# Output tiles' moments on ScalarE, and every second residual sum on VectorE straight from PSUM

## What was changed

ScalarE makes the output tiles' moments: one activation with a running sum, a scaling to minus the mean, and one square with that as bias, whose sum is the variance; GpSimd scales that sum and adds the epsilon ahead of its power. VectorE's moments and the joins are gone. Gating of odd tiles is written back into the PSUM bank of the projection, and VectorE adds the input from there, one slot later and inside the next pass; GpSimd keeps the adds of the even tiles. Output slots begin one pass earlier (FIRST), gating follows six slots behind (LAG), and the turning and projecting of a tile pair stands one round later on TensorE and ScalarE.

```diff
-FIRST = WOVEN * NP - 3
+FIRST = WOVEN * NP - 4
-LAG = 5
+LAG = 6
+        def by_vector(n):
+            return n % 2 == 1
@@ GpSimd
             def out_scales(q):
                 lo, hi = NORMS[q]
-                pool.wait_ge(s_fv, q + 1)
+                pool.wait_ge(s_fv, hi)
+                pool.tensor_scalar(var[:, lo:hi], var[:, lo:hi], 1.0 / D, EPS, ALU.mult, ALU.add).then_inc(s_fe, 1)
+                pool.wait_ge(s_fe, q + 1)
                 pool.tensor_tensor(rstd[:, lo:hi], var[:, lo:hi], neghalf[:, lo:hi], ALU.pow).then_inc(s_fr, hi - lo)
...
-                        if s == (hi if hi < NT - 1 else LATE + 1) and hi < NT:
+                        if s == (hi + 1 if hi < NT - 1 else LATE + 1) and hi < NT:
                             out_scales(q)
-                    if s > LAG:
+                    if s > LAG and not by_vector(s - LAG - 1):
                         sum_up(s - LAG - 1)
@@ ScalarE
+            def out_moments(lo, hi):
+                for n in range(lo, hi):
+                    act.wait_ge(s_fl[n % SL], 16 * (n // SL + 1))
+                    act.wait_ge(s_fv, n - 1) if n >= 2 else None
+                    act.activation(ojunk[:, n % 2, :], f_on[:, n % FR, :], ACT.Copy, accum_out=osum[:, n:n + 1]).then_inc(s_os, 1)
+                act.wait_ge(s_os, hi)
+                act.activation(onm[:, lo:hi], osum[:, lo:hi], ACT.Copy, scale=-1.0 / D).then_inc(s_onm, hi - lo)
+                act.wait_ge(s_onm, hi)
+                for n in range(lo, hi):
+                    act.activation(ojunk[:, n % 2, :], f_on[:, n % FR, :], ACT.Square, bias=onm[:, n:n + 1],
+                                   accum_out=var[:, n:n + 1]).then_inc(s_fv, 1)
...
             for j in range(NT // 2):
                 normed(j)
-                if j > 0:
-                    out_turned(2 * j - 2, 2 * j)
-                    turned_back(j - 1)
                 if j + 1 < NT // 2:
                     moments(j + 1)
...
+                if j > 1:
+                    out_turned(2 * j - 4, 2 * j - 2)
+                if j > 0:
+                    turned_back(j - 1)
                 silu_g(j)
+                if j < NT // 2 - 1:
+                    out_moments(2 * j, 2 * j + 2)
             turned_back(NT // 2 - 1)
+            out_turned(NT - 4, NT - 2)
             for n in range(NT - 2, NT):
                 out_turned(n, n + 1)
+                out_moments(n, n + 1)
@@ TensorE
                 if n >= 4:
-                    pe.wait_ge(s_sgm, n - 1 if n == NT - 1 else n // 2 * 2 - 2)
+                    before = (n + 1) // 2 - 1 if n == NT - 1 else n // 2 - 1
+                    pe.wait_ge(s_gp, 2 * before)
+                    pe.wait_ge(s_rd, before)
@@ VectorE
-            def out_stats(n):
-                dve.wait_ge(s_fl[n % SL], 16 * (n // SL + 1))
-                dve.bn_stats(stats[:, n, :], f_on[:, n % FR, :]).then_inc(s_fb, 1)
-
-            def out_spread(q):
-...
             def gated(n):
...
+                if by_vector(n):
+                    dve.scalar_tensor_tensor(out=projected(n), in0=projected(n), scalar=rstd[:, n:n + 1],
+                                             in1=x_acc[:, n, 0:D], op0=ALU.mult, op1=ALU.mult).then_inc(s_gp, 1)
+                    return
...
+            def added(n):
+                dve.wait_ge(s_gp, n + 1)
+                dve.wait_ge(s_xl[n % SL], 16 * (n // SL + 1))
+                dve.tensor_tensor(fx[:, n % SL, :], projected(n), fx[:, n % SL, :], ALU.add).then_inc(s_rd, 1)
@@ two_shared_steps, after the first sum_row
+                if out_tile is not None and LAG < out_tile <= NT - 2 + LAG and by_vector(out_tile - LAG - 1):
+                    added(out_tile - LAG - 1)
@@ after the second product's outer multiply
-                if out_tile is not None and (out_tile < NT - 2 or out_tile == LATE):
-                    out_stats(min(out_tile, NT - 2))
@@ after gated
-                for q, (lo, hi) in enumerate(NORMS):
-                    if out_tile is not None and hi < NT and out_tile == (hi - 1 if hi < NT - 1 else LATE):
-                        out_spread(q)
@@ after the last pass
-            for n in range(OUTS - LAG, NT - 1):
-                gated(n)
-            out_stats(NT - 1)
-            out_spread(len(NORMS) - 1)
-            gated(NT - 1)
+            for n in range(OUTS - LAG - 1, NT):
+                if n >= OUTS - LAG:
+                    gated(n)
+                if by_vector(n):
+                    added(n)
```

More of the change, by code:

```diff
@@ L141, in build @@
         ysum = sb("ysum", [P, NT])
+        osum = nmean
+        onm = shift
         ynm = sb("ynm", [P, NT])
@@ L176, in build @@
         o5 = (FR + 2 * SL) * D
+        o6 = o5 + 4 * D
+        ojunk = work[:, o6:o6 + 2 * D].rearrange("p (u d) -> p u d", u=2)
         oTs = work[:, o5:o5 + 4 * D].rearrange("p (u h c t) -> p u h c t", u=2, h=2, c=KC)
@@ L257, in build @@
         s_fl = [sem(f"s_fl{n}") for n in range(SL)]
-        s_fb = sem("s_fb")
-        s_fs = sem("s_fs")
+        s_os = sem("s_os")
+        s_onm = sem("s_onm")
         s_fv = sem("s_fv")
+        s_fe = sem("s_fe")
         s_fr = sem("s_fr")
@@ L266, in build @@
         s_s = sem("s_s")
-        s_sgm = sem("s_sgm")
+        s_gp = sem("s_gp")
+        s_rd = sem("s_rd")
         s_xl = [sem(f"s_xl{n}") for n in range(SL)]
@@ L413, in fetch @@
                 if n >= SL:
-                    sp.wait_ge(s_fb, n - SL + 1)
+                    sp.wait_ge(s_fv, n - SL + 1)
                 sp.dma_start(f_on[:, n % FR, :], o_r[n]).then_inc(s_fl[n % SL], 16)
@@ L422, in store @@
             def store(n):
-                sp.wait_ge(s_res, n + 1)
+                if by_vector(n):
+                    sp.wait_ge(s_rd, n // 2 + 1)
+                else:
+                    sp.wait_ge(s_res, n // 2 + 1)
                 sp.dma_start(out_v[n], fx[:, n % SL, :]).then_inc(s_out[n % SL], 16)
@@ L571, in sum_up @@
                 pool.wait_ge(s_xl[n % SL], 16 * (n // SL + 1))
-                pool.wait_ge(s_sgm, n + 1)
+                pool.wait_ge(s_gp, n + 1)
                 pool.tensor_tensor(fx[:, n % SL, :], fx[:, n % SL, :], f_sg[:, n % SL, :], ALU.add).then_inc(s_res, 1)
@@ L625, in _ @@
                     out_scales(len(NORMS) - 1)
-                sum_up(n)
+                if not by_vector(n):
+                    sum_up(n)
         @block.scalar
@@ L792, in turned_back @@
                 act.wait_ge(s_gB, j + 1)
-                act.activation(x_acc[:, 2 * j:2 * j + 2, 0:D], psB[0][:, :].rearrange("p (n d) -> p n d", n=2), ACT.Copy,
-                               scale=float(D) ** 0.5).then_inc(s_g2, 2)
+                act.activation(x_acc[:, 2 * j:2 * j + 2, 0:D], psB[0][:, :].rearrange("p (n d) -> p n d", n=2), ACT.Copy).then_inc(s_g2, 2)
             def out_turned(lo, hi):
@@ L974, in _ @@
                     turn_back(j - 1)
-                    for n in (2 * j - 2, 2 * j - 1):
+                if j > 1:
+                    for n in (2 * j - 4, 2 * j - 3):
                         out_turn(n)
@@ L979, in _ @@
                     add_experts(j + 2)
-                if j > 0:
-                    for n in (2 * j - 2, 2 * j - 1):
+                if j > 1:
+                    for n in (2 * j - 4, 2 * j - 3):
                         project_out(n)
             turn_back(NT // 2 - 1)
+            for n in (NT - 4, NT - 3):
+                out_turn(n)
+            for n in (NT - 4, NT - 3):
+                project_out(n)
             for n in range(NT - 2, NT):
@@ L1141, in gated @@
                 dve.wait_ge(s_fr, n + 1)
+                if by_vector(n):
+                    dve.scalar_tensor_tensor(out=projected(n), in0=projected(n), scalar=rstd[:, n:n + 1],
+                                             in1=x_acc[:, n, 0:D], op0=ALU.mult, op1=ALU.mult).then_inc(s_gp, 1)
+                    return
                 if n >= SL:
-                    dve.wait_ge(s_res, n - SL + 1)
+                    dve.wait_ge(s_res, (n - SL) // 2 + 1)
                 dve.scalar_tensor_tensor(out=f_sg[:, n % SL, :], in0=projected(n), scalar=rstd[:, n:n + 1],
-                                         in1=x_acc[:, n, 0:D], op0=ALU.mult, op1=ALU.mult).then_inc(s_sgm, 1)
+                                         in1=x_acc[:, n, 0:D], op0=ALU.mult, op1=ALU.mult).then_inc(s_gp, 1)
+            def added(n):
+                dve.wait_ge(s_gp, n + 1)
+                dve.wait_ge(s_xl[n % SL], 16 * (n // SL + 1))
+                dve.tensor_tensor(fx[:, n % SL, :], projected(n), fx[:, n % SL, :], ALU.add).then_inc(s_rd, 1)
             def center_weight():
```

## The computation

```python
xn = layernorm(x)
# s: a gated delta-rule recurrence, 16 heads of 16, over 512 time steps
def step(S, inp):                       # S: b, h, 16, 16
    qt, kt, vt, at, gkt = inp
    S = S * exp(gkt)[..., None]
    sab = einsum('bhk,bhkv->bhv', at, S)
    S = S + kt[..., None] * (sab[..., None, :] + vt[..., None, :])
    return S, einsum('bhk,bhkv->bhv', qt, S)
o = scan(step, 0, ...)                  # b, n, 256
o = o * sigmoid(xn @ Wog1 @ Wog2)
mu = o.mean(-1); var = ((o - mu) ** 2).mean(-1)
s = ((o - mu) * rsqrt(var + 1e-5) * norm_w) @ Wo
# g: silu of the layernorm of a top-2-of-8 expert FFN (256 -> 1024 -> 256, gelu)
g = silu(layernorm(sum_e cw[:, e] * ffn_e(xn)) * gamma + beta)
out = x + s * g
```

## Where the time went without the edit

| | |
|---|---|
| median of three runs | 1216.42 us |
| profiled execution | 1215.06 us, span 1213.3 us |
| VectorE busy over the span | 1125.2 us (93%) |
| GpSimd / ScalarE / TensorE busy | 933.9 / 378.4 / 922.0 us |
| first tile's moments on VectorE | at 1027.7 us |
| last read of the recurrence on VectorE ends | at about 1195.8 us |
| 1060 to 1100 us: VectorE / GpSimd / ScalarE busy | 39.48 / 35.37 / 20.25 of 40 us |

### Profiler output for the unedited kernel

One profiled execution on the slowest core, in us unless ns is written; L12 is line 12 of the kernel. 1 busy time (PEld: TensorE's weight loads), 2 busy tenths in 40 slices (PEclk: granted clock), 3 DMA queues, 4 the chain that ended last, 5 costly groups with the idle time before them and its releaser, 6 DMA issues.

```text
span 1213.3 us, 17295 instructions
## 1 busy us (share of the span) xinstructions
PE 922.0 (76%) x3777; PEld 681.2 (56%) x3778; DVE 1125.2 (93%) x3457; ACT 378.4 (31%) x968; POOL 933.9 (77%) x918
## 2 busy tenths in 40 slices
PE   5888888310009899999999999999999993666651
PEld 2343433100007688888888778888788882555540
DVE  3789999999999999999999999999999999999994
ACT  3444545300003233333222233322233321544440
POOL 3766766538771888888888888888888888888983
PEclk9798998655558999999999999999999996788885
DMA  5565666464324566666666666666666635546221
GB/s 164 170 226 183 186 206 192 141 196 143 103 90 126 161 203 204 192 189 195 204 193 185 181 203 190 185 201 203 183 186 190 204 91 164 139 136 172 80 68 49
DMA packets 238034, 202.59 MB, mean 167 GB/s; under 512 B 140401, under 2 KB 216017, under 8 KB 237969
## 3 DMA queue, kind: packets, MB, share of 16 engines
q1 hardware_dynamic: 160930, 82.81, 25.9%
q10 hardware_dynamic: 70224, 100.49, 24.9%
q0 software_dynamic: 6816, 18.69, 4.6%
HBM read 139.42 MB, written 62.54 MB: 166 GB/s over the span
## 4 chain that ended last, share of the span: by engine, by line
PE 48%; DVE 25%; POOL 10%; issue 7%; DMA 6%; SPq 3%; ACT 0%; DVEq 0%; ACTq 0%; POOLq 0%
PE psF L909 22%; PE psA L897 21%; POOL xs_d L509 6%; PE psF L911 4%; DVE obh L1193 3%; DMA rec_d<-work 3%; DMA work<-xs_d 2%; SPq L345 2%; DVE ubuf L1209 2%; POOL prod_a L320 1%; PE psT L885 1%; DVE prod_a L1204 1%; DVE work L1027 1%; DVE psB L1246 1%; DVE ubuf L1251 1%
## 5 line engine op out<-in xcount | busy, mean ns | idle before, releaser
L320 POOL TENSOR_TENSOR prod_a<-state,rbh 128x512 f32<-128x512 f32 x200 | 254.3, 1271 | 103.7 <-DVE state L1264 78.2
L909 PE MATMUL psF<-wts,work 128*128 128x256 f32 x1248 | 290.1, 386 | 1.9 <-ACT work L716 1.0
L897 PE MATMUL psA<-xT,wts 128*128 128x256 f32 x1248 | 282.6, 385 | 0.8 <-ACT xT L710 0.8
L897 PEld LDWEIGHTS psA<-xT,wts 128*128 128x128 f32 x1248 | 235.5, 191 | 45.2 <-issue 13.8
L909 PEld LDWEIGHTS psF<-wts,work 128*128 128x128 f32 x1248 | 231.9, 191 | 47.5 <-issue 16.1
L337 POOL TENSOR_TENSOR prod_q<-state,rbh 128x512 f32<-128x512 f32 x175 | 221.9, 1268 | 0.0
L1193 DVE TENSOR_REDUCE obh<-prod_q 128x16 f32<-128x272 f32 x512 | 219.6, 429 | 0.0
L716 ACT ACTIVATE work<-psA,b_sb 128x256 f32<-128x256 f32 x312 | 130.8, 470 | 162.4 <-PE psA L897 156.2
L727 ACT ACTIVATE work<-psF,work 128x256 f32<-128x256 f32 x78 | 36.9, 473 | 256.6 <-PE psF L911 249.1
L885 PE MATMUL psT<-ident,work 128*128 128x128 f32 x156 | 24.1, 278 | 117.9 <-DMA work<-xs_d 117.9
L1251 DVE TENSOR_REDUCE ubuf<-prod_a 128x16 f32<-128x272 f32 x200 | 86.4, 432 | 25.6 <-POOL prod_a L320 25.5
(11 more groups left out here) (175 smaller groups left out, 1527.2 us busy)
## 6 DMA issues: line engine op xcount, KB each, us to landing
wts<-in_L_ffn_W_dram ACTq DMA_DIRECT2D x78, 1024.0 KB
rec_d<-work SPq DMA_DIRECT2D x32, 768.0 KB
rbh<-rec_d SPq DMA_DIRECT2D x32, 768.0 KB, 5.8
xs_d<-zero SPq DMA_DIRECT2D x26, 387.0 KB, 9.2
work<-xs_d ACTq DMA_DIRECT2D x39, 258.0 KB
wts<-y_d ACTq DMA_DIRECT2D x16, 512.0 KB, 5.1
x_acc<-in_L_attn_x_dram SPq DMA_DIRECT2D x32, 128.0 KB
o_d<-obh SPq DMA_DIRECT2D x32, 128.0 KB, 6.2
```

What stands on the lines that cost most here:

```text
L320: eng.tensor_tensor(prod_a[:, n, 1:3, :, 0:HD], state[:, g % SR, :, :].unsqueeze(1).broadcast_to(wide), rows.unsqueeze(2).broadcast_to(wid ...
L897: mm = pe.matmul(psA[m // 2 % 2][:, m % 2 * MT:(m % 2 + 1) * MT], w1_sb[v][:, c, m * P:(m + 1) * P], xgT[:, c, :], start=(c == 0), stop=(c ...
L909: pe.matmul(psF[q][:, 0:D], hT[:, m, q * P:(q + 1) * P], w2_sb[v][:, m, :], start=(m == 0), stop=False)
```

## Timing with the edit

The kernel now needs 1.5% less time.

The changed kernel takes 1200.28 us (median of four runs, 1196.01 to 1210.87) where the kernel before, run beside it, took 1218.41 us (four runs, 1215.03 to 1222.14). The ratio is 0.9848, with a 95% interval of 0.9808 to 0.9887: 18.5 us less by the ratio. The profiled execution took 1202.44 us.

The account below looks back on a forecast made before the run. VectorE was taken to set the pace in the last 190 us. Net 22.9 us off it, 5 us given back by GpSimd and 0.5 us of tail: 1216.4 - 22.9 + 5 + 0.5 = 1199 us, between 1192 and 1209.

Parts of the forecast that it names:

- The joins off VectorE: Passes joining four output tiles' moments on VectorE: a joining costs 2.4 us, nine in the loop, so 21.6 us less.
- The moments' instruction off VectorE: Output tiles' moments on VectorE: mostly filled a dependency gap, 0.2 us for each of 30 tiles, 6 us less.
- The odd tiles' adds on VectorE: An add for every second tile costs VectorE a full issue step, 0.33 us; fourteen in the loop, 4.7 us more.
- GpSimd gives back 5 us: Output stage: passes with row preparation, four tiles' roots and an add delay the multiply VectorE waits for; 5 us more.
- The tail: Kernel end: tile 31's moments now come behind its transposed copy on ScalarE, costing about 0.5 us.
- The strongest way to lose: ScalarE's pair chain runs over two passes, GpSimd blocks on moments before its products: 1239 us; any slower result had 0.04.
- the 7.3 forecast: ScalarE in the output stage: some 2.3 us more per pair of tiles, about 7.3 of 8.0 us, still fits.

## Looking back

### Why the prediction was right, and where its terms were off

The forecast was 1199 us (1192 to 1209), from 1216.4 us; measured were 1200.28 us against 1218.41, by the ratio 18.5 us less where 17.4 were forecast. The main cause is the one it named, VectorE's joins of the output tiles' moments leaving the loop: with the moments' instruction back on VectorE the changed kernel took 1202.55 us, with eight joins back on top 1218.92 us, so eight joins are 16.4 us. Term by term, over the 36 passes from the last one without output work to the end of the recurrence (173.15 us before, 154.44 after):

- **The joins off VectorE, forecast 21.6 us less.** The size was read off a cheap one, 2.4 us, for each of nine. From the nine passes with a join, less their neighbours without, they were 24.9 us: three of the nine, which met an instruction of GpSimd's row preparation (products that GpSimd makes for the next chunk) as well, cost 3.3 us each, and one 2.9. The prediction said nothing of why four instructions on four columns take 2.4 us, and that is the finding. With GpSimd idle they took 0.55 us; in the loop three of the four end within 0.03 us of the GpSimd instruction beside them. With the joins' values in PSUM, so that no instruction has two SBUF inputs, and two instructions more, a join took 0.82 us beside GpSimd's product, and the kernel before fell to 1202.48 us from 1216.09 with the moments still on VectorE. So most of the gain was to be had without moving any work: what was paid for was holding-up, not arithmetic. The Trainium skill has the rule in "SBUF — State Buffer", section "Who interferes with whom": "A DVE instruction with two SBUF inputs contends with a GpSimd instruction that reads SBUF" (DVE is VectorE). The trace agrees: 1.30 us beside GpSimd, 0.15 to 0.17 us with GpSimd idle or with one input in PSUM.
- **The moments' instruction off VectorE, forecast 6 us less.** Passes went from 4.02 to 3.82 us: 0.2 us for each of 30 tiles, as said. Put back alone into the changed kernel it cost 1.9 us in the 27 passes where it isn't mixed with a wait for data, since passes that wait for GpSimd hide it.
- **The odd tiles' adds on VectorE, forecast 4.7 us more.** 4.16 us for a pass with one, 3.82 without: 0.33 us, 14 times, as said. That holds only because the gating stays in PSUM: with the gating written into SBUF, the add went from 0.41 to 0.71 us on average, and the 36 passes became 3.2 us longer.
- **GpSimd gives back 5 us.** The forecast was that the product that VectorE waits for starts late in passes where the row preparation, the roots of four tiles and an add stand in front of it on GpSimd. VectorE's waits for that product went from 1.3 to 6.3 us (1020 to 1180 us), so the size was right. The source was so in part: 3.0 us fall in the three passes of that kind, 2.8 us in six passes where the row preparation meets the three small instructions for the experts' gate (`spreads`), which the forecast did not name, and 0.5 us in one more. With all adds on VectorE the waits fell to 1.0 us, with all on GpSimd they rose to 14.4 us (1203.34 us beside 1216.09 us of before).
- **What the forecast put at nothing.** The copy at the head of a chunk, SBUF to SBUF, now meets GpSimd's product and takes 1.29 us instead of 0.38, three times, 2.7 us. The Trainium skill, again in "SBUF — State Buffer", section "Who interferes with whom", has `copy` among the instructions that can take the ports GpSimd needs, and the trace agrees with 1.29 us. GpSimd isn't late there; it is the other way round. In the kernel before, those three small instructions held the product back until 1.01 us after the start of the state add, and the copy, at 0.71 us, came first. In the changed kernel the product starts at 0.50 us, and the copy, at 0.73 us, finds it running. Output slots that begin one pass earlier put the three instructions behind the product at the head of a chunk in the order of GpSimd's code, so this cost comes with the earlier slots. The eight profiles agree: 1.28 to 1.29 us in the five where the copy starts after the product, 0.37 to 0.39 in the three where it comes first or more than 2 us later.
- **The tail, forecast 0.5 us longer, was 0.9 us shorter** (20.4 to 19.5 us). The forecast was that the last tile's moments, now behind its transposed copy on ScalarE, cost that much. This step failed. Up to the end of the last add it grew by 0.1 us (13.71 to 13.85 us from the last state add); but behind it 5.6 us went to the end where 6.7 us went when GpSimd made the add. The five profiles with the last add on VectorE have 5.5 to 5.7 us there, the three with it on GpSimd 6.7. Why the end comes sooner wasn't tried. Nor were the earlier output slots and the longer lag run by themselves.

The sum by measured terms is -24.9 - 6.0 + 4.6 + 5.0 + 2.7 = -18.6 us, against -18.7; 0.9 us that the first moments had waited for data went too, and passes in which GpSimd was late, longer by 0.1 to 0.2 us than their waits, offset that. So the overrun of the joins' term paid for the copies that were overlooked, and that the total came within 1.1 us of the forecast is in part luck.

The strongest way to lose was 1239 us, if ScalarE's work for a pair of tiles ran over two passes. It didn't: ScalarE was busy for 31.1 of 40 us (1060 to 1100 us), where it had 20.25 before, and from 1030 to 1175 us it waited 27.5 us for GpSimd in front of its own scaling. For a pair of tiles that is 6.2 us of 8.0, less than the 7.3 forecast: 2.3 us more per pair were about right, but with the 20.25 of 40 us of before they add up to 6.4. GpSimd's late product and the held-up copy, timeline of the changed kernel:

```profile
1101.19 0.73 POOL L605 TENSOR_TENSOR rbh<-rbh 128x256 f32<-128x256 f32 x1
1101.45 0.42 DVE L1294 TENSOR_TENSOR state<-psB,outer 128x256 f32<-128x256 f32 x1
...
1102.01 0.19 POOL L581 TENSOR_SCALAR var<-var 128x4 f32<-128x4 f32 x1
1102.35 1.01 POOL L583 TENSOR_TENSOR rstd<-var,neghalf 128x4 f32<-128x4 f32 x1
...
1103.32 0.73 POOL L588 TENSOR_TENSOR work<-work 128x256 f32<-128x256 f32 x1
...
1104.01 1.27 POOL L330 TENSOR_TENSOR prod_a<-state,rbh 128x512 f32<-128x512 f32 x1
...
1105.31 0.43 DVE L1283 TENSOR_REDUCE ubuf<-prod_a 128x16 f32<-128x272 f32 x1 [1.02 <-POOL prod_a L330]
...
1111.22 0.42 DVE L1294 TENSOR_TENSOR state<-psB,outer 128x256 f32<-128x256 f32 x1
...
1111.72 1.27 POOL L330 TENSOR_TENSOR prod_a<-state,rbh 128x512 f32<-128x512 f32 x1
1111.95 1.29 DVE L1207 COPY prod_a<-rbh 128x256 f32<-128x256 f32 x1
```

The first product starts at 1104.01, 2.1 us after the end of the state add that released it (1101.45 to 1101.87), behind four other instructions; VectorE's reduce waits 1.02 us for it. The copy starts 0.23 us after the product at 1111.72 and ends 0.25 us after it. The same place in the kernel before, where the copy came first:

```profile
1113.49 0.41 DVE L1264 TENSOR_TENSOR state<-psB,outer 128x256 f32<-128x256 f32 x1
...
1114.20 0.38 DVE L1177 COPY prod_a<-rbh 128x256 f32<-128x256 f32 x1
1114.29 0.33 POOL L548 TENSOR_TENSOR ysh<-ynm,yrs 128x2 f32<-128x2 f32 x1
...
1114.50 1.26 POOL L320 TENSOR_TENSOR prod_a<-state,rbh 128x512 f32<-128x512 f32 x1
```

### What to carry to other kernels

Where GpSimd works all the time beside a busy VectorE, look first for VectorE instructions whose duration is far over what their columns need and which end with a GpSimd instruction; giving one input a place in PSUM took 13.6 us off the kernel before without moving any work. Work taken off the bounding engine is worth only what the next engine has room for: here GpSimd's list in front of the product gave back 5 us, and moving the remaining adds to VectorE as well cost there what it saved in waits. A shift by one pass is a change of its own: here it decided whether a copy or GpSimd's product came first, at 0.9 us a time. And read a stage from one fixed instruction to another: the two profiled spans differ by 12.6 us, the 36 passes by 18.7, and the runs by 18.5.

### What the runs showed that I had not expected

- The hold-up is shown as busy time, not as idle time: an instruction on four columns took 0.15 us in one place and 1.30 us in another, and VectorE stood at 39.48 of 40 us busy (1060 to 1100 us) in the kernel before; in the changed kernel 37.88.
- It strikes a longer instruction as well as a short one: an add of 256 columns with two SBUF inputs took up to 1.42 us beside a GpSimd product, with one input from PSUM 0.41. In the first case the GpSimd instruction behind it also took longer, 1.45 for 1.27 us.
- The part before the change ended up to 7 us apart from profile to profile, with the same code in it.
